# Zigzag order of the blocks of an adjacency matrix in a nine-product graph kernel: one split block, two turns

### What does this kernel compute?

```python
A1 = a * adj + (1 - a) * I                                  # layer 0
x = layernorm(x + relu((A1 / A1.sum(1)) @ x @ W.T + b))
h = adj @ x / clip(adj.sum(1), 1)                           # layer 1
x = layernorm(x + x @ W_self + h @ W_neigh)
u = x                                                       # layer 2, three rounds
for _ in range(3):
    v = mlp(adj @ u, uv weights)        # three linear layers, leaky_relu(0.01) after each
    u = mlp(adj @ v, vu weights)        # the last u isn't used
x = layernorm(x + v)
x = layernorm(x + (adj / rowsum) @ x @ W_in                 # layer 3
                + (adj.T / colsum) @ x @ W_out)
```

### What does the change do?

The order of the blocks becomes one plan for all products, a list of visits (one load) and turns (one block in one product). Products 0 to 6 all serve the product behind: the even ones go up the rows, the odd ones down, and each block on one side of the diagonal gets a second turn, two visits later at the earliest, for the next product. Products 1 to 7 load 36 blocks each. In product 0 the 28 blocks below the diagonal are split and multiplied in three float32r matmuls a piece; the other 36 stay float32. `raw` goes from 4 buffers to 3, the halves from 4 to 5 (4 while product 0 runs). The epilogue's steps are placed by half turns. The first linear layer of an MLP is applied to the rows before the next product (`rows` takes the next `W1`) except in product 2. Leaky ReLU is one ScalarE instruction (Prelu). In product 0 the transpose of `x` is loaded instead of made on TensorE, and the constants are awaited at the start and no longer at the second row chunk. Loops are unrolled.

```diff
-RING = 4
-HALF = 4
+RING = 3
+HALF = 5
+LAG = 2
...
+def groups_of(p, row):
+    if p == 0:
+        return list(range(row, NG)) + list(range(row))
+    if p == NPROD - 1:
+        return list(range(NG))
+    if p == NPROD - 2:
+        return list(range(row, NG))
+    return [row] + (list(range(row)) if p % 2 == 0 else list(range(NG - 1, row, -1)))
+
+def rows_of(p):
+    return list(range(NCH)) if p % 2 == 0 or p == NPROD - 2 else list(range(NCH - 1, -1, -1))
+
+def serves_next(p, row, g):
+    return p < NPROD - 2 and (g < row if p % 2 == 0 else g > row)
+
+def plan():
+    visits, turns = [], []
+    for p in range(NPROD):
+        late = []
+        for row in rows_of(p):
+            groups = groups_of(p, row)
+            shared = [g for g in groups if serves_next(p, row, g)]
+            for g in groups:
+                v = len(visits)
+                visits.append(Visit(v, p, row, g, p > 0 or g < row))
+                turns.append(Turn(v, p, row, g, False, g == groups[0], g == groups[-1]))
+                if g in shared:
+                    late.append(Turn(v, p + 1, row, g, True, g == shared[0], g == shared[-1]))
+                if late and late[0].v <= v - LAG:
+                    turns.append(late.pop(0))
+        turns += late
+    return visits, turns
...
-    MLP:      dict(hid1=1, hid2=2, rows=3,  agg=3, lin1=4, lin2=5, hi=7,        act1=4, act2=5, sums=6, lo=7),
...
+PE_STEPS = {
+    DIFF: dict(deg=1, rows=1),
+    MEAN: dict(turn=0, rows=1, own=2),
+    MLP_IN: dict(lin1=1, lin2=2, lin3=3, rows=4),
+    MLP: dict(lin2=2, lin3=3, rows=4),
+    MLP_NORM: dict(lin2=2, rows=3),
...
+ACT_STEPS = {
+    MLP: dict(act1=0, act2=2, act3=3, hi=4),
...
+DVE_STEPS = {
+    MLP: dict(agg=0, lo=4),
...
 # SyncE
+                    if before.split:
+                        sp.wait_ge(lo_done, SPLITS[before.v] + 1)
+                    else:
+                        sp.wait_ge(acc_step, before.v + 1)
+                        sp.wait_ge(act_groups, before.v + 1)
+                        sp.wait_ge(pe_turns, GONE[before.v])
...
 # ScalarE
+                    nc.scalar.activation(h1[:, :], ps_h1[:, :] if p == 2 else agg[:, :], ACT.Prelu,
+                                         bias=col_bias[tag(p) + "_b1"][:, :], alpha=SLOPE).then_inc(h1_ready, 1)
...
 # VectorE, product 0: both for a split block
+                        nc.vector.tensor_tensor(acc[:, :], acc[:, :], loaded, ALU.add).then_inc(acc_step, 1)
+                if vis.split:
+                    dve.wait_ge(act_groups, v + 1)
+                    nc.vector.tensor_tensor(a_lo[:, SLOT[v], :], loaded, a_hi[:, SLOT[v], :].bitcast(F32),
+                                            ALU.subtract).then_inc(lo_done, 1)
...
 # TensorE
+                    elif kind in HIDDEN_KINDS:
+                        pe.wait_ge(h3_ready, n + 1)
+                        last = by_rows(ps_rows, h3, w[tag(p + 1) + "_W1"])
...
+            pe.wait_ge(consts_in, n_const)
+            for u, t in enumerate(TURNS):
+                vis = VISITS[t.v]
+                bank = ps_part[j % 2] if t.part else ps_main[e % 2]
...
+                product = split_product if vis.split else whole_product
+                for j in range(GJ):
+                    last = product(bank, t, j)
+                    if j == 1:
+                        for done, step in steps.get(2 * u + 1, []):
+                            epilogue(done, step)
+                last.then_inc(pe_turns, 1)
+                for done, step in steps.get(2 * u + 2, []):
+                    epilogue(done, step)
```

More of the change, by code:

```diff
@@ L68 @@
[L68 to L106, removed]
@@ L109, in chunks @@
[L109 to L129, removed]
@@ L132, in slot_before @@
[L132 to L157, removed]
+DIFF, MEAN, MLP_IN, MLP, MLP_NORM, INMSG, OUTMSG = range(7)
@@ new lines @@
+KIND = [DIFF, MEAN, MLP_IN, MLP, MLP, MLP, MLP_NORM, INMSG, OUTMSG]
+LN_KINDS = (DIFF, MEAN, MLP_NORM, OUTMSG)
+MLP_KINDS = (MLP_IN, MLP, MLP_NORM)
+HIDDEN_KINDS = (MLP_IN, MLP)
+Visit = namedtuple("Visit", "v p row g split")
+Turn = namedtuple("Turn", "v q row g part first final")
+def groups_of(p, row):
[6 more added lines that the diff above has]
+    return [row] + (list(range(row)) if p % 2 == 0 else list(range(NG - 1, row, -1)))
@@ new lines @@
+VISITS, TURNS = plan()
+NV, NT = len(VISITS), len(TURNS)
+GONE = [0] * NV
+for _u, _t in enumerate(TURNS):
+    GONE[_t.v] = _u + 1
+NEEDS = {}
+for _u, _t in enumerate(TURNS):
+    NEEDS.setdefault((min(_t.q, NPROD - 2), _t.g, _t.q == 0 and VISITS[_t.v].split), _u)
+NEEDS = {u: k for k, u in NEEDS.items()}
+ENDS = [(t.q, t.row) for t in TURNS if not t.part and t.final]
+END_TURN = {(t.q, t.row): u + 1 for u, t in enumerate(TURNS) if not t.part and t.final}
+ORDER = {pr: e for e, pr in enumerate(ENDS)}
@@ new lines, with split_slots @@
+STARTS = {(t.q, t.row): u for u, t in reversed(list(enumerate(TURNS))) if not t.part and t.first}
+PARTS = [(t.q, t.row) for t in TURNS if t.part and t.final]
+PART_TURN = {(t.q, t.row): u + 1 for u, t in enumerate(TURNS) if t.part and t.final}
+PART_ORDER = {pr: j for j, pr in enumerate(PARTS)}
+def split_slots():
+    slot, earlier, holder, n = {}, {}, {}, 0
+    n0 = sum(w.split for w in VISITS if w.p == 0)
+    for w in VISITS:
+        if not w.split:
+            continue
+        s = n % (HALF - 1) if w.p == 0 else (n - n0) % HALF
+        slot[w.v], earlier[w.v] = s, holder.get(s)
+        holder[s], n = w.v, n + 1
+    return slot, earlier
@@ new lines, with visit_ticks @@
+SLOT, EARLIER = split_slots()
+SPLITS = {v: i for i, v in enumerate(SLOT)}
+def visit_ticks():
+    ticks = []
+    for w in VISITS:
+        if w.split:
+            t = 2 * GONE[EARLIER[w.v]] if EARLIER[w.v] is not None else 0
+        else:
+            t = 0
+        if w.v >= RING:
+            b = VISITS[w.v - RING]
+            t = max(t, ticks[b.v] if b.split else 2 * GONE[b.v])
+        ticks.append(max([t] + ticks[-1:]))
+    return ticks
+TICK = visit_ticks()
+VISITS_AT = {}
+for _w in VISITS:
+    VISITS_AT.setdefault(TICK[_w.v], []).append(_w)
@@ new lines, with steps_by_tick @@
+DVE_STEPS = {
+    DIFF: dict(mix=0, degree=1, sums=1, norm=3, lo=3),
+    MEAN: dict(agg=0, sums=1, norm=3, lo=3),
+    MLP_IN: dict(agg=0, lo=4),
+    MLP: dict(agg=0, lo=4),
+    MLP_NORM: dict(agg=0, sums=3, norm=4, lo=4),
+    INMSG: dict(agg=0, sums=1),
+    OUTMSG: dict(agg=0, sums=1, norm=3),
+}
+def steps_by_tick(table):
+    out = {}
+    for e, (p, row) in enumerate(ENDS):
+        for name, after in table[KIND[p]].items():
+            out.setdefault(2 * END_TURN[p, row] + after, []).append((e, name))
+    return out
@@ L158, in adj_resnorm, with count @@
+TICKS = range(2 * NT + 12)
+def count(kinds, e):
+    return sum(KIND[p] in kinds for p, _ in ENDS[:e])
+def adj_resnorm(nc, x, xt, at_blocks, a_blocks, mats, rows, cols, alpha, ident_d, out):
     with ExitStack() as ctx:
@@ L184, in adj_resnorm @@
[L184 to L190, removed]
+        x_hi = [sb(f"x_hi{i}", [P, JT * P], F32R) for i in range(2)]
+        x_lo = [sb(f"x_lo{i}", [P, JT * P], F32R) for i in range(2)]
+        partial = sb("partial", [P, NCH, CH])
+        agg, h1, h2, h3 = (sb(k, [P, CH]) for k in ("agg", "h1", "h2", "h3"))
@@ L263, in adj_resnorm @@
         prep = sem("prep")
-        stored = sem("stored")
+        stored = [sem(f"stored{i}") for i in range(2)]
+        n_const = 16 * (1 + len(mats) + len(cols) + len(rows) + 1)
         def source(p):
-            return [None, 0, 1, 0, 1, 0, 1, 0, 0][p]
+            return 1 if p == NPROD - 1 else p % 2
         def target(p):
[L272 to L281, removed]
@@ L283, in per_row, with chunk @@
-        def per_row(t, c, q):
-            h, b = c
-            return t.rearrange("p (h b q) -> p h b q", b=2, q=QT)[:, h, b, q:q + 1]
+            return (p + 1) % 2
+        def chunk(t, row):
+            return t[:, row * CH:(row + 1) * CH]
         def tile(t, q):
             return t[:, q * P:(q + 1) * P]
[L291 to L317, removed]
-            if p in FOLLOWS:
-                eng.wait_ge(agg_added, NCH * FOLLOWS[p] + k + 1)
-            else:
-                eng.wait_ge(agg_copied, NCH * (p - sum(f < p for f in FOLLOWS)) + k + 1)
+        def chunk_tile(t, row, q):
+            return tile(t, QT * row + q)
@@ L323, in adj_resnorm, with per_row, tag, wait_landed @@
+        def per_row(t, row, q):
+            return t[:, QT * row + q:QT * row + q + 1]
+        def tag(p):
+            return "uv" if p % 2 == 0 else "vu"
+        def wait_landed(eng, v):
+            eng.wait_ge(raw_in[v % RING], 16 * (v // RING + 1))
+        def wait_rows_free(eng, e):
+            if e and KIND[ENDS[e - 1][0]] in HIDDEN_KINDS:
+                eng.wait_ge(x_done, e)
+            elif e:
+                eng.wait_ge(rows_read, e - count(HIDDEN_KINDS, e))
         block = ctx.enter_context(nc.Block())
@@ L354, in adj_resnorm @@
```

(209 more changed lines are left out.)

545 lines of the change are left out of this document (209 added, 336 removed).

### What does the profiler show before the change?

One profiled execution on the slowest core, in us unless ns is written; L12 is line 12 of the kernel. 1 busy time (PEld: TensorE's weight loads), 2 busy tenths in 40 slices (PEclk: granted clock), 3 DMA queues, 4 the chain that ended last, 5 costly groups with the idle time before them and its releaser, 6 DMA issues.

```text
span 1842.7 us, 21091 instructions
## 1 busy us (share of the span) xinstructions
PE 1795.8 (97%) x7584; PEld 1364.4 (74%) x7584; DVE 1438.7 (78%) x1439; ACT 1120.7 (61%) x1227; POOL 0.2 (0%) x4
## 2 busy tenths in 40 slices
PE   7999999999999999999999999999999999999997
PEld 3444457777788888777788788777878887887775
DVE  5999989898865655898776556998867657888887
ACT  6777766767655543666664445666654546666664
POOL 0000000000000000000000000000000000000000
PEclk9999999999999999999999999999999999999999
DMA  8888888888976665888877556888776657999995
GB/s 331 277 289 277 286 294 326 323 328 323 343 295 231 226 221 203 301 324 294 323 261 264 207 204 231 324 305 324 271 270 215 228 204 257 347 359 349 352 347 203
DMA packets 79184, 522.18 MB, mean 283 GB/s; under 512 B 9088, under 2 KB 15104, under 8 KB 16128
## 3 DMA queue, kind: packets, MB, share of 16 engines
q1 hardware_dynamic: 74880, 519.02, 78.1%
q10 hardware_dynamic: 4224, 2.10, 0.4%
HBM read 518.98 MB, written 2.10 MB: 283 GB/s over the span
## 4 chain that ended last, share of the span: by engine, by line
PE 71%; DVE 13%; DMA 6%; issue 5%; ACT 4%; DVEq 0%; ACTq 0%; SPq 0%
PE ps_main L673 14%; PE ps_main L674 14%; PE ps_main L675 14%; PE ps_main L690 10%; DVE a_lo L476 7%; PE ps_part L674 4%; PE ps_part L673 4%; PE ps_part L675 4%; ACT a_hi L377 4%; DMA raw<-in_a 3%; DMA raw<-in_at 3%; PE ps_rows L714 3%; PE ps_hid L735 2%; PE ps_hid L740 2%; DVE rows_out L612 1%
## 5 line engine op out<-in xcount | busy, mean ns | idle before, releaser
L476 DVE TENSOR_TENSOR a_lo<-raw,a_hi 128x2048 fp32r<-128x2048 f32 x428 | 974.8, 2290 | 262.9 <-ACT a_hi L377 257.7
L377 ACT CAST a_hi<-raw 128x2048 fp32r<-128x2048 f32 x428 | 813.3, 1909 | 250.3 <-PE ps_part L675 91.1
L673 PE MATMUL ps_main<-a_hi,x_hi 128*128 128x512 f32 x1712 | 711.2, 415 | 23.5 <-DVE a_lo L476 20.6
L674 PE MATMUL ps_main<-a_lo,x_hi 128*128 128x512 f32 x1712 | 669.3, 391 | 0.0
L675 PE MATMUL ps_main<-a_hi,x_lo 128*128 128x512 f32 x1712 | 669.3, 391 | 0.0
L673 PEld LDWEIGHTS ps_main<-a_hi,x_hi 128*128 128x128 f32 x1712 | 322.2, 188 | 124.8 <-DVE a_lo L476 30.6
L674 PEld LDWEIGHTS ps_main<-a_lo,x_hi 128*128 128x128 f32 x1712 | 322.5, 188 | 80.2 <-issue 18.7
L675 PEld LDWEIGHTS ps_main<-a_hi,x_lo 128*128 128x128 f32 x1712 | 322.0, 188 | 69.1
L690 PE MATMUL ps_main<-raw,x_in 128*128 128x512 f32 x512 | 226.5, 601 | 11.4 <-DMA raw<-in_at 11.4
L690 PEld LDWEIGHTS ps_main<-raw,x_in 128*128 128x128 f32 x512 | 97.3, 193 | 129.2 <-issue 116.9
L370 ACT ACTIVATE junk<-raw 128x512 bf16<-128x512 f32 x256 | 157.7, 617 | 43.4 <-DMA raw<-in_at 42.9
(11 more groups left out here) (89 smaller groups left out, 842.4 us busy)
## 6 DMA issues: line engine op xcount, KB each, us to landing
raw<-in_at SPq DMA_DIRECT2D x428, 1024.0 KB, 5.0
raw<-in_a SPq DMA_DIRECT2D x64, 1024.0 KB, 6.9
x_in<-in_x SPq DMA_DIRECT2D x8, 256.0 KB, 8.1
out<-rows_out ACTq DMA_DIRECT2D x8, 256.0 KB, 4.8
w_uv_W<-in_uv_W SPq DMA_DIRECT2D x3, 64.0 KB, 9.7
w_vu_W<-in_vu_W SPq DMA_DIRECT2D x3, 64.0 KB, 6.8
w_W_t<-in_W_t SPq DMA_DIRECT2D x1, 64.0 KB, 11.7
w_W_self<-in_W_self SPq DMA_DIRECT2D x1, 64.0 KB, 11.5
```

Of the source, the lines that this page charges most:

```text
L377: nc.scalar.copy(a_hi[:, place(slot, n, HALF), :], loaded).then_inc(act_groups, 1)
L476: nc.vector.tensor_tensor(a_lo[:, k, :], loaded, a_hi[:, k, :].bitcast(F32), ALU.subtract).then_inc(dve_groups, 1)
L673: nc.tensor.matmul(bank[:, :], tile(hi, jt), block_hi, start=first and j == 0, stop=False)
L674: nc.tensor.matmul(bank[:, :], tile(hi, jt), block_lo, start=False, stop=False)
```

### How fast was the old version?

| | before |
|---|---|
| median of 3 runs | 1843.02 us (1839.47 to 1848.36) |
| profiled execution, span | 1842.7 us |
| TensorE busy (matmul) | 1795.8 us, 97% |
| VectorE busy | 1438.7 us, 78% |
| ScalarE busy | 1120.7 us, 61% |
| loaded | 519 MB, 283 GB/s over the span |
| loads of 1 MB | 428 + 64 |

### What happened to the run time?

Slower: a run takes 9.8% more time than it did.

The changed kernel takes 2024.78 us (median of 4 runs, 2022.28 to 2025.55) against 1844.62 us for the kernel before on the same chip: a ratio of 1.0977, 95% interval 1.0953 to 1.1001. It is 180 us slower; the forecast was 1810 us.

The account below looks back on a forecast made before the run. TensorE was taken to bound nearly the whole kernel. The sum 1843 - 22 - 4 - 9.5 - 5 (short waits in later pairs) + 6 + 5 + 5 gave about 1818, lowered to 1810 us for overlapping waits; range 1765 to 1860.

Parts of the forecast that it names:

- TensorE saves about 26 us in product 0, by fewer passes and no transposes: Product 0: 28 split blocks at 2.72 us instead of about 3.5 save 22 us; dropping transposes saves about 4 us.
- Steps half a turn apart, behind a cast and a subtraction, cost about 5 us net where rows are short: Epilogue steps 1.36 us apart, behind a 1.91 us cast and 2.29 us subtraction: about 5 us net lost at short rows.
- its rival: 40 MLP row chunks each hold TensorE 1.5 us behind a cast: 60 us more, about 1870 us; slower had chance 0.19.
- Three raw buffers cost 5 us in the last product: Last product: its 64 blocks still serve one turn each, so three raw buffers lose about 5 us.
- the 17.8 us at the end: TensorE idle time at the kernel's end before the change, put down to every block being loaded for one turn.
- Product 1's 9.5 us of idle time should go: Product 1: loading only 36 blocks should remove its 9.5 us of TensorE idle time.
- The wait for the constants costs 6 us: Kernel start: waiting for all constants before the first matmul adds about 6 us.

### Why was the prediction wrong?

The forecast was 1810 us, faster; measured were 2024.8, 180 us slower. The main cause is where the epilogue, the work on a finished row, now stands in the engines' queues. TensorE comes for a row's sum half a turn or one turn behind the row's end (a turn is one block in one product, 2.72 us); before, it came one to three turns behind in all rows but a few short ones and the last. The sum is often not there by then: VectorE's copy of it out of PSUM, the memory that TensorE sums into, stands in VectorE's in-order queue behind the subtraction for a block four visits further on, and so behind that block's load and cast. TensorE, in order as well, stands. Its waits ahead of epilogue matmuls rose from 6.6 to about 146 us. With only the sum moved one subtraction earlier the kernel took 1943.9 us, 81 less; with the by-rows step of products 0, 7 and 8 (the matmuls that put a weight matrix to the finished rows) a turn and a half later, 1971.7, 53 less; with four raw buffers, 1983.2, 42 less; with all three, 1863.0, 1.0092 times the kernel before (1.0066 to 1.0118).

The sum is not late in the same way everywhere. In product 8 its copy starts on average 5.8 us behind the row's last matmul, 2.7 before the change, and TensorE comes half a turn behind in place of two turns. In products 2 to 5 the copy is no later than it was (2.0 to 2.2 us against 2.4 to 2.6), only TensorE comes too soon: in product 2 half a turn behind the row, in products 3 to 5 one turn behind, and there for ScalarE's activation of the sum, where the kernel before asked for the sum alone.

Point by point:

- **TensorE saves about 26 us in product 0, by fewer passes and no transposes.** Right: a float32 block takes 8 records 0.429 us apart, 3.43 us (the forecast had 3.5), a split one 12 at 0.227, so 28 blocks save 19.8 us, and the transposes had cost 3.4; together 23. The saving was real and was buried: with no block of product 0 split, product 0 got 27 us shorter in spite of longer matmuls, and product 1, which then loaded all 64 blocks, 28 longer (2029.2 us in all).
- **Steps half a turn apart, behind a cast and a subtraction, cost about 5 us net where rows are short.** This is the step that failed: the waits at these steps rose by about 140 us, and not in short rows alone. The forecast saw the in-order cast and subtraction, and named the same mechanism as its rival: 1.5 us for each of 40 MLP rows, 60 us, 1870 us in all. In those 40 rows (products 2 to 6) the waits ahead of epilogue matmuls came to 45.0 us, 1.1 each. But the rival stopped at the MLP rows: in products 0, 1, 7 and 8 TensorE comes half a turn behind the row's end too, and they got another 101 us of such waits (22.0, 16.3, 19.4 and 43.6).
- **Three raw buffers cost 5 us in the last product.** Product 8 grew by 44.0 us. A buffer is back after a load of 4.9 us, a cast of 1.91 and a subtraction of 2.29, 9.1 us; by three that is 3.03 us a block where TensorE takes 2.72, and with four 2.28. The forecast didn't do this sum. A fourth buffer alone gave 21.7 us of it back, the later steps alone 18.4, both 39.0: the buffers decide how far VectorE is behind when a row ends (with four the copy of the sum starts 3.6 us behind it in place of 5.8), the steps whether TensorE must stand for it. Of the 17.8 us at the end that the forecast put down to blocks loaded for one turn, 6.6 lie behind the last matmul.
- **Product 1's 9.5 us of idle time should go.** Its loads did go, but idle time came back as waits for the sum: the stretch from product 1's first matmul to product 2's, 64 turns both times, took 209.4 us before and 219.7 after.
- **The wait for the constants costs 6 us.** It cost 12.2: TensorE's first matmul waits for the last bias until 19.3 us, where the first block was enough at 7.1.
- **The clock was not in the sum at all.** The mean granted clock fell from 0.996 to 0.962. It has two levels, 1.2 and 2.4 GHz, so the time at 1.2 GHz is about 2 x 0.038 x 2023.6 = 154 us, against some 15 before. If it were matmuls throughout, half of it, 77 us, would be the price; that is an upper bound, and no run takes the clock's part from that of the waits. With all three edits the clock is 0.988.

A reading behind these errors was that a TensorE busy for 97% leaves little to lose or gain except in its own work. Busy time went up by 34 us while the work in product 0 got shorter by 23: a record lasts 0.39 us where the next matmul follows after 0.23, so up to 0.16 us of each wait counts as busy, and at the lower clock a record lasts 0.63 us. The Trainium skill says as much (Trainium Kernel Development and Optimization, Performance Expectations): busy time of the matmul row is a bad metric for how close a kernel is to its limit, since matmuls are pipelined. This case's trace agrees, with those numbers.

That ScalarE and VectorE take their instructions strictly in order is also in the Trainium skill (TensorE: Matmul & The Clock Gate, Architectural detail: the array is 16× 32×32, not 1× 128×128). The trace agrees: in product 8 a copy of the sum started at 1802.73 us, just as the subtraction ahead of it (from 1800.53, 2.29 us) ended, although the row's matmuls had been done since 1797.

What stays open: the last 18 us. By the stretches of the kernel with all three edits they lie at the start (8.6 us), in product 8 (11.8) and in products 1 to 6 (7.8), less what products 0 and 7 gain (5.5 and 4.7); none of these was taken apart further. The four-buffer kernels load two constants fewer, which is 3.3 us of their gain. How much the later steps would give in products 1 to 6 wasn't tried. Nor was the fifth pair of halves, which lets the subtractions run one block further ahead of the sum, taken back by itself, nor the folded first layer or the one-instruction activation.

### What carries over to other kernels?

Before steps of an epilogue are moved closer to the end of the work they follow, write down what stands ahead of each in its engine's queue, for every stage and not only the commonest: the distance has to cover the load, cast and subtraction of the blocks that run ahead, or the step goes ahead of them in the queue. Buffers are to be counted by the time of one round trip, divided by their number, against the time the consumer takes for a block: here 9.1 us by three, 3.03, against 2.72. A saving on engines that are not the bound can buy nothing: 112 loads and 84 subtractions fewer went with 180 us more, since the change put about 140 us of waits into the bound engine's own queue.

### What was not expected of the hardware?

The price of a wait on TensorE can be more than the wait. In product 0 a stop of 3.12 us, for a subtraction, is followed within 1.2 us by the lower clock: from 252.32 to 255.30 us the granted clock is 0.50 of full speed, the lower of its two levels (1.2 and 2.4 GHz), and the matmuls come 0.43 us apart in place of 0.23.

```profile
247.69 0.39 PE L644 MATMUL ps_main<-a_hi,x_lo 128*128 128x512 f32 x1
251.20 0.50 PE L642 MATMUL ps_main<-a_hi,x_hi 128*128 128x512 f32 x1 [3.12 <-DVE a_lo L472]
...
253.17 0.63 PE L642 MATMUL ps_main<-a_hi,x_hi 128*128 128x512 f32 x1
253.60 0.63 PE L643 MATMUL ps_main<-a_lo,x_hi 128*128 128x512 f32 x1
...
255.64 0.39 PE L642 MATMUL ps_part<-a_hi,x_hi 128*128 128x512 f32 x1
255.87 0.39 PE L643 MATMUL ps_part<-a_lo,x_hi 128*128 128x512 f32 x1
```

The Trainium skill has this as a clock that falls back to half rate when a loop of matmuls waits for its loads (TensorE: Matmul & The Clock Gate, HAM oscillation — how this bites in real kernels). The trace agrees as to the fall, here with waits for another engine's step: 0.89 of full speed was granted over product 8, where a wait of 5 to 7 us comes in seven of the eight rows. Behind the wait of 5.07 us in product 8 the eight by-rows matmuls ran at 0.50 and took 2.05 us; behind one of 3.04 us in product 0 they still had the full clock and took 1.16. In these stretches the lower clock comes with or after a wait, so it enlarges the loss; whether it also brings about waits of its own, no run shows.
